# Cross-attention kernel: t of two heads from one matmul, copied between partition halves, with a rebuilt opening

**Profile.** How to read it: one execution, slowest core, us unless ns; L and a number is a source line. 1 busy time by engine, 2 the same in 40 slices (tenths; PEclk the granted TensorE clock), 3 DMA queues, 4 the chain that set the end, 5 groups by cost and what they waited for, 6 DMA issues and landing times.

```text
span 245.0 us, 8138 instructions
## 1 busy us (share of the span) xinstructions
PE 214.4 (87%) x2746; PEld 199.0 (81%) x2746; DVE 214.4 (87%) x447; ACT 194.2 (79%) x391; POOL 195.6 (80%) x188
## 2 busy tenths in 40 slices
PE   0663597799889999999999999999999999998962
PEld 0563476699779999999999999999999999996851
DVE  3288998999997999999999999999999999997684
ACT  2244324999788999999999999999999999999860
POOL 3036995877998998989898989898989999998580
PEclk9999999999999999999999999999999999999996
DMA  6999601121032121212121212121212121010000
GB/s 141 219 284 211 141 3 55 32 58 36 2 89 64 36 68 35 64 33 64 33 64 33 64 33 64 33 64 33 64 33 64 37 64 36 13 33 17 13 0 23
DMA packets 13412, 15.08 MB, mean 62 GB/s; under 512 B 2064, under 2 KB 11920, under 8 KB 13200
## 3 DMA queue, kind: packets, MB, share of 16 engines
q1 hardware_dynamic: 13072, 14.16, 21.9%
q10 hardware_dynamic: 320, 0.66, 1.2%
HBM read 5.90 MB, written 1.05 MB: 28 GB/s over the span
## 4 chain that ended last, share of the span: by engine, by line
PE 64%; DVE 11%; POOL 9%; issue 5%; DMA 4%; ACT 4%; SPq 1%; POOLq 0%
PE ps_max L420 10%; PE ps_sc L401 10%; PE ps_sc L402 10%; POOL p_lo L609 8%; PE ps_t L383 6%; PE ps_z L361 6%; PE ps_z L363 5%; PE ps_z L362 5%; PE ps_t L384 5%; DMA x_res<-x_tiles 4%; PE ps_m L455 3%; PE ps_m L454 3%; DVE neg_max L738 1%; DVE x_seq L648 1%; ACT p_full L529 1%
## 5 line engine op out<-in xcount | busy, mean ns | idle before, releaser
L609 POOL TENSOR_TENSOR p_lo<-p_full,p_hi 128x512 f16<-128x512 f32 x122 | 142.8, 1189 | 23.1 <-ACT p_full L529 23.0
L738 DVE TENSOR_REDUCE neg_max<-ps_max 128x2 f32<-128x512 f32 x128 | 84.4, 663 | 0.0
L529 ACT ACTIVATE p_full<-ps_sc 128x512 f32<-128x512 f32 x128 | 78.4, 613 | 0.5 <-POOL p_lo L609 0.5
L527 ACT ACTIVATE p_hi<-ps_sc 128x512 f16<-128x512 f32 x128 | 77.0, 602 | 1.9 <-PE ps_sc L402 1.8
L401 PE MATMUL ps_sc<-t_a,c_seq 128*128 128x256 f32 x256 | 67.8, 286 | 0.2 <-ACT p_full L529 0.2
L402 PE MATMUL ps_sc<-t_b,c_seq 65*128 65x256 f32 x256 | 67.4, 284 | 0.0
L361 PEld LDWEIGHTS ps_z<-u_hi,p_hi 128*128 128x128 f16 x512 | 46.4, 97 | 13.2 <-issue 10.8
L361 PE MATMUL ps_z<-u_hi,p_hi 128*128 128x65 f16 x512 | 52.9, 194 | 3.2 <-DVE p_lo L783 2.4
L362 PE MATMUL ps_z<-u_lo,p_hi 128*128 128x64 f16 x512 | 52.7, 192 | 0.0
L363 PE MATMUL ps_z<-u_hi,p_lo 128*128 128x65 f16 x512 | 52.7, 193 | 0.0
L519 ACT ACTIVATE t_a<-ps_t 128x512 fp32r<-128x512 f32 x60 | 35.9, 598 | 18.5 <-PE ps_t L384 17.5
(11 more groups left out here) (101 smaller groups left out, 311.3 us busy)
## 6 DMA issues: line engine op xcount, KB each, us to landing
ctx_raw<-ctx SPq DMA_DIRECT2D x8, 256.0 KB, 17.0
c_seq<-c_all SPq DMA_DIRECT2D x16, 128.0 KB, 2.0
x_seq<-x_all SPq DMA_DIRECT2D x14, 128.0 KB, 2.0
c_max<-c_all SPq DMA_DIRECT2D x14, 128.0 KB, 2.0
x_res<-x_tiles SPq DMA_DIRECT2D x4, 256.0 KB, 7.2
z_n<-ctx_flat SPq DMA_DIRECT2D x1, 1024.0 KB, 14.7
c_seq<-c_all SPq DMA_DIRECT2D x16, 64.0 KB, 2.0
out<-x_res SPq DMA_DIRECT2D x16, 64.0 KB, 1.7
```

The lines of the kernel that those rows point to most:

```text
L527: nc.scalar.activation(p_hi[:, buf, :, :].rearrange("p t s -> p (t s)"), scores, ACT.Exp).then_inc(act_phi, 1)
L529: nc.scalar.activation(p_full[:, head % 2, :], scores, ACT.Exp).then_inc(act_p, 1)
L609: nc.gpsimd.tensor_tensor(p_lo[:, buf, :, :].rearrange("p t s -> p (t s)"), p_full[:, head % 2, :], p_hi[:, buf, :, :].rearrange("p t s -> ...
L738: nc.vector.tensor_reduce(neg_max[:, (par + dn) % 2, head, :], ps_max[:, head % 2, :].rearrange("p (t s) -> p t s", t=KT), X, ALU.max, neg ...
```

**Timings so far.**

- time, median of 3 runs: 246.29 us (245.14 to 249.33)
- profiled execution, its own time: 246.8 us
- span of its trace: 245.0 us
- busy: TensorE / VectorE / ScalarE / GpSimd: 214.4 / 214.4 / 194.2 / 195.6 us
- instructions in the trace: 8138

**Reference program.**

```python
mu = jnp.mean(input, axis=(1, 2), keepdims=True)
var = jnp.var(input, axis=(1, 2), keepdims=True)
xn = (input - mu) * jax.lax.rsqrt(var + EPS) * gamma[None, :, None] + beta[None, :, None]
q = jnp.einsum('oc,ncs->nos', Wq, xn) + bq[None, :, None]
kv = jnp.einsum('od,nds->nos', Wkv, context) + bkv[None, :, None]
# q, k, v are split into 8 heads of 64 channels
att = jax.nn.softmax(jnp.einsum('nhqc,nhkc->nhqk', q * scale, k * scale), axis=-1)
y = jnp.einsum('nhqk,nhkc->nhqc', att, v)
out = jnp.einsum('co,nos->ncs', Wo, y) + bo[None, :, None]
return input + out
```

**Change tried.** From sequence 1 on, the matmul of t takes 128 columns of A that belong to two heads (the second copy of one and the first copy of the next), so that its result holds one head in partitions 0 to 63 and another in 64 to 127. DMAs copy the halves so that each head again stands in both (`up`, `dup` for the high part, `tb` for the low part). The maxima take such a mixed tile as weights and a block-diagonal padded context `c_pad` of 512 columns as the moving side. Sequence 0 keeps the old form. x and the context are loaded with two sequences in 128 partitions, the context once instead of three times; their high parts come from ScalarE, most low parts from GpSimd. The maxima of sequence 0 are transposed and loaded in two parts of four heads. Tables say which step does what in the opening; all steps are unrolled, and there are 8 probability buffers instead of 4 and 3 context buffers instead of 2. Core of the diff:

```diff
-T_AHEAD, MAX_AHEAD, AV_BEHIND = 14, 12, 3
+T_AHEAD, T_LO_AHEAD, MAX_AHEAD, AV_BEHIND = 12, 11, 11, 4
+UP_AHEAD, TB_AHEAD, DUP_AHEAD = 11, 10, 7
+P_BUFS = 8
+C_BUFS = 3
+WARM_MEAN, WARM_T = 16, 2
+        def packed(tile, m, k):
+            return tile[:, m % 2, 4 * k:4 * k + 4, :].rearrange("p (j two) s -> p two j s", two=2)
...
         @block.sync
-                    for slot, rows in ((0, P), (1, C)):
-                        sp.dma_start(x_to[0:rows, q, slot:slot + 1, :], x_from[0:rows, bass.ds(m, 1), :]).then_inc(dma_xseq[q], 16)
-                    sp.dma_start(c_max_to[:, q:q + 1, :], c_from[:, bass.ds(m, 1), :]).then_inc(dma_cmax[q], 16)
+                    for k in range(2):
+                        sp.dma_start(c_pad_to[k * C:(k + 1) * C, m % 2, k:k + 1, :], c_hi_from[half(m), j:j + 1, :]).then_inc(dma_cpad[m % 2], 16)
...
+                for turn, m, k in turns_at(UP_FIRST, UP_AHEAD, n, h):
+                    if m > 0:
+                        sp.wait_ge(act_thi, turn + 1)
+                        own, other = packed(t_a_io, m, k)[:, 0], packed(t_a_io, m, k)[:, 1]
+                        for to in range(2):
+                            sp.dma_start(other[to * C:(to + 1) * C], own[C:P]).then_inc(dma_up[m % 2][k], 16)
+                for turn, m, k in turns_at(TB_FIRST, TB_AHEAD, n, h):
+                    if m > 0:
+                        sp.wait_ge(dve_tlo, turn + 1)
+                        low = packed(t_b_to, m, k)
+                        sp.dma_start(low[0:C, 1], low[C:P, 0]).then_inc(dma_tb[m % 2][k], 16)
+                for turn, m, k in turns_at(DUP_FIRST, DUP_AHEAD, n, h):
+                    if m > 0:
+                        sp.wait_ge(pe_s1, m * H + 4 * k + 4)
+                        sp.wait_ge(dve_tlo, turn + 1)
+                        sp.wait_ge(dma_up[m % 2][k], 32 * fills(m))
+                        own = packed(t_a_io, m, k)[:, 0]
+                        sp.dma_start(own[C:P], own[0:C]).then_inc(dma_dup[m % 2][k], 16)
...
         @block.tensor
-                    for k in range(2):
-                        mm(bank[:, k * S:(k + 1) * S], a_hi[:, head + k, :], x_seq[:, q, 0, :], start=True, stop=False)
-                        last = mm(bank[:, k * S:(k + 1) * S], a_lo[:, head + k, :], x_seq[:, q, 1, :], start=False, stop=True)
+                    for j in range(2):
+                        first = (2 * k + j) * 2 * C if m == 0 else (4 * (2 * k + j) + 1) * C
+                        mm(bank[:, j * S:(j + 1) * S], a_hi_cols[:, first:first + 2 * C], x_seq[:, q, 0, :], start=True, stop=False)
+                        last = mm(bank[:, j * S:(j + 1) * S], a_lo_cols[:, first:first + 2 * C], x_seq[:, q, 1, :], start=False, stop=True)
...
+                    if m > 0 and head % 4 == 0:
+                        pe.wait_ge(dma_up[q][head // 4], 32 * fills(m))
+                        pe.wait_ge(dma_dup[q][head // 4], 16 * fills(m))
+                        pe.wait_ge(dma_tb[q][head // 4], 16 * fills(m))
...
-                    for qt in range(KT):
-                        last = mm(ps_max[:, bank, qt * S:(qt + 1) * S], t_a[:, q, head, qt * P:(qt + 1) * P], c_m,
+                        head, qt = unit // 2 * 2, unit % 2
+                        last = mm(ps_max[:, bank, :], t_a[:, q, head, qt * P:(qt + 1) * P], c_pad[:, q, :, :].rearrange("p k s -> p (k s)"),
                                   start=True, stop=True)
...
         @block.scalar
+            act.wait_ge(dve_scale, 1)
+            act.wait_ge(dma_x[0], 16)
+            for slot in range(2):
+                nc.scalar.activation(x_seq[0:C, 0, slot, :], x_raw[0:C, 0, :], ACT.Identity, bias=xn_shift[0:C, 0:1],
+                                     scale=xn_scale[0:C, 0:1]).then_inc(act_x0, 1)
...
         @block.gpsimd
-            split_ctx(0)
-            split_ctx(1)
+            def x_low(j):
+                nc.gpsimd.tensor_tensor(x_lo[:, j, :], xn[:, j, :], x_hi[:, j, :].bitcast(fp32), ALU.subtract).then_inc(pool_xlo, 1)
...
         @block.vector
-            normalise(0)
-            normalise(1)
-            x_low(0)
-            x_low(1)
-            nc.vector.tensor_reduce(tops[:, 0:1], ctx_spread, X, ALU.max, apply_absolute_value=True).then_inc(dve_tops, 1)
+                for turn, m, k in t_lo_at(n, h):
+                    if m == 0:
+                        to, high, rows = t_b[0:C, 0, 2 * k:2 * k + 2, :], t_a[0:C, 0, 2 * k:2 * k + 2, :], slice(0, C)
+                    else:
+                        to, high, rows = packed(t_b, m, k)[:, 0], packed(t_a, m, k)[:, 0], slice(0, P)
```

More of the change, by code:

```diff
@@ L137, in xattn_program @@
[L137 to L140, removed]
+        dma_x = [sem(f"dma_x{g}") for g in range(len(X_LOADS))]
@@ L146, in xattn_program @@
+        dma_up = [[sem(f"dma_up{q}{k}") for k in range(2)] for q in range(2)]
+        dma_dup = [[sem(f"dma_dup{q}{k}") for k in range(2)] for q in range(2)]
+        dma_tb = [[sem(f"dma_tb{q}{k}") for k in range(2)] for q in range(2)]
+        dma_negmax_part = [sem(f"dma_negmax_part{k}") for k in range(2)]
         dma_out = [sem(f"dma_out{b}") for b in range(2)]
@@ L164, in at, with x_ready, c_ready, neg_max_loads @@
             dn, head = divmod(h + shift, H)
[L165 to L188, removed]
+            return (n + dn, head) if 0 <= n + dn < N else None
+        def x_ready(eng, m):
+            if m == 0:
+                eng.wait_ge(act_x0, 2)
+                eng.wait_ge(dve_x0, 1)
+                eng.wait_ge(dve_ones, 1)
+            else:
+                eng.wait_ge(dma_xseq[m % 2], 32 * (m // 2 + m % 2))
+        def c_ready(eng, m):
+            if m == 0:
+                eng.wait_ge(act_c0, 1)
+                eng.wait_ge(dve_c0, 1)
+                eng.wait_ge(dve_ones, 2)
+            else:
+                eng.wait_ge(dma_cseq[m % C_BUFS], 32 * (m // C_BUFS + (m % C_BUFS > 0)))
+        def neg_max_loads(m):
+            return m // 2 + m % 2
         def lo_done(eng, m, head):
             i = m * H + head
-            by_vector = sum(j <= i for j in LO_ON_VECTOR) if isinstance(i, int) else 0
-            if isinstance(i, int) and i in LO_ON_VECTOR:
+            by_vector = sum(j <= i for j in LO_ON_VECTOR)
+            if i in LO_ON_VECTOR:
                 eng.wait_ge(dve_plo, by_vector)
@@ new lines, in issued, with heads_at, pairs_at @@
+        def issued(first, i, steady, limit):
+            return min(limit, first[i + H] if i + H < len(first) else steady)
+        def heads_at(first, lead, n, h):
+            i = n * H + h
+            done = 0 if i == -H else issued(first, i - 1, i + lead, N * H)
+            return tuple(divmod(e, H) for e in range(done, issued(first, i, i + lead + 1, N * H)))
+        def pairs_at(first, lead, n, h):
+            i = n * H + h
+            done = 0 if i == -H else issued(first, i - 1, (i - 1 + lead) // 2 + 1, N * PAIRS)
+            return tuple((e // PAIRS, e % PAIRS * 2) for e in range(done, issued(first, i, (i + lead) // 2 + 1, N * PAIRS)))
@@ new lines, in turns_at, with t_at, t_lo_at @@
+        def turns_at(first, lead, n, h):
+            i = n * H + h
+            limit = PAIRS + 2 * (N - 1)
+            done = 0 if i == -H else issued(first, i - 1, PAIRS + (i - 1 + lead - H) // 4 + 1, limit)
+            turns = range(done, issued(first, i, PAIRS + (i + lead - H) // 4 + 1, limit))
+            return tuple((t, 0, t) if t < PAIRS else (t, (t - PAIRS) // 2 + 1, (t - PAIRS) % 2) for t in turns)
+        def t_at(n, h):
+            return turns_at(T_FIRST, T_AHEAD, n, h)
+        def t_lo_at(n, h):
+            return turns_at(T_LO_FIRST, T_LO_AHEAD, n, h)
@@ new lines, in max_at, with u_at, mt_at @@
+        def max_at(n, h):
+            return heads_at(MAX_FIRST, MAX_AHEAD, n, h)
+        def u_at(n, h):
+            if n < 1 or (n, h) < (1, 3):
+                i = n * H + h
+                return next(((e // 2, e % 2) for e, s in enumerate(U_FIRST) if s == i), None)
+            return (n + 1, h // 4) if h in (3, 7) and 1 <= n < N - 1 else None
+        def mt_at(n, h):
+            if n < 1:
+                i = n * H + h
+                return next((((0, 0), (0, 1), (1, 0))[e] for e, s in enumerate(MT_FIRST) if s == i), None)
+            return (n + 1, 0) if h == 5 and 1 <= n < N - 1 else None
@@ new lines, in av_at, with due, run @@
+        def av_at(n, h):
+            return next(iter(pairs_at(AV_FIRST, -AV_BEHIND, n, h)), None)
+        def due(first, later, n, h):
+            i = n * H + h
+            return next((e for e, s in enumerate(first) if s == i), later.get(i))
+        X_STAGE_LATER = {(m - 3) * H + 5: m - 1 for m in range(3, N)}
+        C_STAGE_LATER = {(m - 2) * H: m - 1 for m in range(3, N)}
+        NEG_MAX_LATER = {(m - 1) * H + 6: m + 1 for m in range(2, N)}
+        def run(step):
+            for n in range(-1, N + 2):
+                for h in range(H):
+                    step(n, h)
@@ L237, in chunk, with half, loaded @@
         def chunk(c):
```

(139 more changed lines are left out.)

704 lines of the change are left out of this document (333 added, 371 removed).

**Predicted.** TensorE was taken to set the pace, with GpSimd the next limit. From 246.3 us, 9 us for mid-kernel and 7 us for the opening were subtracted, giving 230 us, range 222 to 240.

**After the run.** The edit saved 3.3% of the run time.

| | before | after |
|---|---|---|
| time, median | 246.23 us (245.14 to 249.33, 4 runs) | 238.95 us (237.43 to 241.23, 4 runs) |
| span of the trace | 245.0 us | 239.4 us |
| busy: TensorE / VectorE / ScalarE / GpSimd | 214.4 / 214.4 / 194.2 / 195.6 us | 209.7 / 185.5 / 184.8 / 184.7 us |
| DMA packets, bytes | 13412, 15.08 MB | 31091, 29.05 MB |

The ratio of the times is 0.967, with a 95% interval of 0.961 to 0.973: faster by 3.3% (the medians of the table alone give 0.970). The profiled execution after was the slowest of its four (241.23 us), so its trace shows 5.6 of the 7.3 us.

The account below looks back on a forecast made before the run.

Parts of the forecast that it names:

- TensorE goes to 11.0 us per sequence, 0.6 us realised, 9 us in all: Mid-kernel: halving t takes TensorE from 11.9 to 11.0 us per sequence, GpSimd stays at 10.7; 9 us gained in all.
- TensorE alone, with 0.95 us less work and the maxima at no extra cost: From sequence 1 on: 8 t matmuls replace 16, 0.12 us apart, saving about 0.95 us per sequence; maxima keep their columns.
- 11.9 us per sequence, from 67 heads counted in 100 us: Mid-kernel before the change: a head costs 1.49 us, so a sequence of eight 11.9 us, paced by TensorE.
- GpSimd takes perhaps 6 us in all into this stretch: Mid-kernel: GpSimd, at 10.7 us per sequence, also takes low parts of x and the context, perhaps 6 us in all.
- The opening, 10 us earlier and 7 us counted: Opening: 128-partition loads, sequence 0 formed in its buffers and scores after half the maxima start scores 10 us earlier; 7 counted.
- work formerly done ahead: Opening: some work once done before the stream now falls into it, so 7 us are counted of 10 us.
- The strongest way to the other side, copies of t waited for at every fourth score: One in-order DMA queue: eight more DMAs per sequence delay scores, giving about 248 us; chance of slower 0.05.
- thirty groups for 18 us: Score groups behind copies of t: 0.6 us more wait in each of 30 groups would cost 18 us.

**Why the prediction was wrong.**

The direction was right and the size was not: 16 us were forecast, 7.3 us measured. **The main cause of the measured gain is the halved t product**: with the rebuilt opening, the unrolling and the buffers kept and t put back to its old form, the kernel took 246.7 us, as before (ratio 1.001, 0.997 to 1.005); with the halved t it took 238.95 us (0.967). This holds for one order of the old t: in another order it took 259.1 us, and better ones were not searched. Whether the halved t would gain as much with the old opening was not run either. **The main reason why the gain is not larger** is that in mid-kernel (sequences 3 to 13, counted from 0) TensorE, relieved of that work, waits for others, 7.1 us in eleven sequences, so that the halved t brings nothing there.

- *"TensorE goes to 11.0 us per sequence, 0.6 us realised, 9 us in all"*: this is the step that failed. Where nothing interferes, a sequence takes 11.55 us instead of 12.1; only four of the eleven mid-kernel sequences do. All eleven together take 133.6 us against 132.9, a gain of nothing. TensorE, never idle there before, pauses for 7.1 us: 3.2 us for GpSimd's low parts and 2.5 us for row maxima that a DMA brings late.
- *TensorE alone, with 0.95 us less work and the maxima at no extra cost*: 1.10 us per sequence of starts of t matmuls did go (2.21 us to 1.11). But even in an undisturbed sequence about half comes back: the products for the maxima, now of 512 columns, take 2.12 us instead of 1.92, with TensorE held up for VectorE's last maximum ahead of their transposition; the matmuls of u, the context times B, and what stands between them and the weighted sums take 0.27 us more, and the first of the two score products 0.14 us more. These short waits hide behind matmuls still in flight, and a busy sum does not show them. The forecast also began from 11.9 us per sequence, from 67 heads counted in 100 us; measured between exponentials it is 12.1.
- *"GpSimd takes perhaps 6 us in all into this stretch"*: I named this cost and then treated it as slack to be averaged. The low parts took 5.7 us and three bias additions, which the forecast left out, 2.1 us. GpSimd's own 10.9 us per sequence leave 0.65 us in a sequence of 11.55, and the work comes in lumps: in sequence 6, 2.2 us of it at once made 12.8 us. With it left out (low parts of later sequences zero, the bias added to the first four sequences alone) the kernel took 235.9 us (0.956), and mid-kernel 3.0 us less. Moved to VectorE instead, the time stayed (0.967), as TensorE then waited for the maxima that VectorE makes.
- *The opening, 10 us earlier and 7 us counted*: the size came out (13.6 us earlier, 7.2 us left at sequence 3), and that is in part luck. The loss on the way was put down to work formerly done ahead, 3 us. But the first three sequences lose 6.4 us (46.0 us against 39.6) although TensorE has less to compute in them than before (24 matmuls of t instead of 48, against somewhat more for the maxima and for u). In the first one, TensorE is busy for 8.5 us at a granted clock of 0.50, where the kernel before has 1.00 throughout; by an estimate from these rows this costs up to 4.3 us. And 2.4 us are a wait for row maxima at the start of sequence 3, nearly absent in the other traces. With the old t 2.7 us are left of an earlier start of 12.6 us: the first three sequences then take 49.4 us, at the same low clock and with 55 t matmuls. So the traces put the 6.3 us by which the halved t is ahead at sequence 14 at 3.4 us in these three sequences, 1.1 us at the start ahead of them, and 1.8 us in mid-kernel, where it makes up for the GpSimd work that the change moved there.
- *The strongest way to the other side, copies of t waited for at every fourth score*: the queue was the right place, at some 10 us of issues per sequence of 12.1, but the wait was another. Not the copies but the row maxima queued behind them were late, at four of the eleven sequence starts and for 2.5 us, not at thirty groups for 18 us. Starting t and maxima one step earlier nearly removed this wait and gained nothing (0.970), as short waits for low parts came instead.

What stays open: the mid-kernel loss beyond the 3.0 us of GpSimd's extra work; why one step earlier costs time even with that work left out (0.973 against 0.956); what the low clock in the opening costs, as no run changed it alone; and whether the instruction loads cause the slow DMA issues that they coincide with.

**What to carry to other kernels.**

When four engines stand at 90 to 100%, relief of one is worth at most the distance to the next, and work parked on another engine must be placed by its lumps: 2 us in one sequence were a stall of 1.1 us, while the mean load looked harmless. An earlier start of the main loop is not a gain of the same size; look at the granted clock in its first sequences and at what was done ahead in the time that is cut, and compare the start of a sequence well behind the opening. To credit one part of a large change, put that part alone back: here the opening looked like the gain in the trace (7.2 us lie before sequence 3), and without the halved t it was worth nothing. A part put back needs an order of its own (two orders of the old t lay 12 us apart), and one that turns out to be needed need not be enough alone.

**What the runs showed of the hardware.**

The granted clock in the opening swings between the two levels. The kernel after, windows of the same columns as above:

```profile
5.00:13.90 8.90, 6.13 (x43) 5.71 (x43) 5.20 (x25) 3.69 (x8) 0.00 (x0) 1.00 1.05 304
13.90:20.80 6.90, 6.90 (x80) 6.88 (x81) 6.41 (x13) 3.05 (x7) 2.04 (x3) 0.51 0.38 117
20.80:27.60 6.80, 3.20 (x24) 2.77 (x24) 5.37 (x11) 4.58 (x10) 2.67 (x4) 1.00 0.12 29
27.60:34.40 6.80, 6.08 (x26) 4.97 (x24) 4.70 (x9) 3.52 (x9) 1.49 (x2) 0.50 0.43 98
```

TensorE is at 2.4 GHz where it is half idle (20.8 to 27.6 us, 3.20 of 6.80 us busy) and at 1.2 GHz in the stretch that follows, where it has most to do. In these rows the level follows the stretch before: TensorE was busy for 6.90 of 6.90 us ahead of the rise at 20.8 us, and for 3.20 of 6.80 us ahead of the fall at 27.6 us. The Trainium skill, page "TensorE: Matmul & The Clock Gate", section "Part 1: The HAM clock gate", says that the array's clock knows only these two levels and follows how busy it has been recently; the rows agree, at 1.00 and 0.50. The matmuls show it: the first score products (27.7 to 34.4 us) against those of 45 to 52 us, columns as in the groups above:

```profile
L538 PE MATMUL ps_sc<-t_a,c_seq 128*128 128x256 f32 x6 | 2.9, 487 | 0.7 <-DMA t_b<-neg_max_rows 0.7
...
L538 PE MATMUL ps_sc<-t_a,c_seq 128*128 128x256 f32 x8 | 2.3, 312 | 0.1
```

The same holds for the kernel before, where the clock column shows 1.00 from the start: its first clock record comes at 43.3 us, and its t matmuls of 21 to 27.5 us took 484 and 418 ns on average (those with `a_hi` and with `a_lo`), against 320 and 278 ns from 45 to 52 us. So the 1.00 ahead of the first record says nothing here; the duration of a matmul does.

In the kernel after, a DMA issue holds the one queue for about 0.6 us, almost whatever it moves (0.57 us for 8 KB, 0.59 to 0.61 us for 128 KB), so sixteen in a sequence fill some 10 of its 12.1 us while the DMA engines are 60% busy.
